# Projections and FFN products as pairs of 64-row tiles, in a new order over the slots

## The diff under test

The projections of q and k are computed together, as are the two halves of v, of the first FFN product and of the second. One operand tile of 128 rows is split into rows 0 to 63 and 64 to 127. In phase 0 product A takes its upper rows and product B its lower rows, in turn, into two banks; in phase 1 each takes the other half and adds to its bank. A phase is a piece of a slot. The transposes of the FFN turn 64 rows at a time into both banks. Evictions of the FFN read both banks in one instruction. The pieces stand at other slots, and the FFN of a half runs later, so that part of it falls into the next batch. The high parts of q and k are made by GpSimd, no longer by ScalarE. The queue of DMAs, GpSimd's order and the end of the kernel follow from that order.

```diff
...
-        bankA, bankB = bank("bankA"), bank("bankB")
+        pair_banks = st_.enter_context(nc.psum_tensor("pair_banks", [128, 2, 512], F32))
+        bankA, bankB = pair_banks[:, 0], pair_banks[:, 1]
...
+        def in_halves(tile):
+
+            return tile[:].rearrange("p (i c) -> p i c", i=2)
+
+        def in_quarters(tile):
+
+            return tile[:].rearrange("p (k r t) -> p r k t", k=NT, r=2)
+
+        TURNED = pair_banks[:, :, 0:HALF].rearrange("p r (k t) -> p r k t", k=NT)
...
+            def high_q(b, ct):
+                pool.wait_ge(q_masked, b * 2 + (ct + 1))
+                pool.tensor_tensor(carrier[0:1, 10:11], minus_half[0:1, 0:1], minus_half[0:1, 0:1], ALU.mult)
+                pool.tensor_copy(q_hi[:], qf[:]).then_inc(q_hi_done, 1)
+
+            def high_k(b, ct):
+                pool.wait_ge(k_masked, b * 2 + (ct + 1))
+                pool.tensor_tensor(carrier[0:1, 11:12], minus_half[0:1, 0:1], minus_half[0:1, 0:1], ALU.mult)
+                pool.tensor_copy(k_hi[:], kf[:]).then_inc(k_hi_done, 1)
+
+            def parts_of_q(b, ct):
+                high_q(b, ct)
+                split_q(b, ct)
...
-            def high_hT(h):
-                act.wait_ge(h_T, h + 1)
-                act.wait_ge(ffn_in, h * 2)
-                act.activation(hT_hi[:], bankA[:], ACT.Copy).then_inc(hT_hi_done, 1)
+                act.activation(in_quarters(hT), TURNED, ACT.Copy).then_inc(hT_copied, 1)
 
             def copy_v(b, i):
-                act.wait_ge(v_proj, b * 2 + (i + 1))
+                act.wait_ge(v_proj, b)
                 wait(act, v_ready, b * NG)
-                act.activation(v_biased[:, 2 * i:2 * i + 2], bankB[:].rearrange("p (s c) -> p s c", s=2), ACT.Copy)\
+                act.activation(v_biased[:, 2 * i:2 * i + 2], pair_banks[:, i].rearrange("p (s c) -> p s c", s=2), ACT.Copy)\
                    .then_inc(v_copied, 1)
 
             def exp_scores(h):
@@ -824,18 +873,17 @@
                 act.activation(escore[:], hU[:, PAD:PAD + E_], ACT.Exp, bias=neg_top[:], accum_out=esum[:])\
                    .then_inc(escore_done, 1)
 
-            def copy_hU(h, n, bank=bankB):
-
-                act.wait_ge(ffn_in, h * 2 + (n + 1))
-                if n == 0:
-                    wait(act, z_done, h)
-                start = PAD + n * FHALF
-                act.activation(hU[:, start:start + FHALF], bank[:, 0:FHALF], ACT.Copy).then_inc(hU_done, 1)
+            def copy_hU(h):
+
+                act.wait_ge(ffn_in, h + 1)
+                wait(act, z_done, h)
+                act.activation(hU[:, PAD:].rearrange("p (i c) -> p i c", i=2), pair_banks[:, :, 0:FHALF], ACT.Copy)\
+                   .then_inc(hU_done, 1)
...
-                    if n == (3 if first else 1) and not last:
-                        high_q(b + 1, 0)
-                    if n == (1 if first else 3) and not last:
-                        high_k(b + 1, 0)
-                    if n == 9 and not last:
-                        high_k(b + 1, 1)
-                    if n == 10 and not last:
-                        high_q(b + 1, 1)
...
             def add_ffn(h, odd):
                 dve.wait_ge(ffn_out, h + 1)
                 wait(dve, y_stored, h * 16)
-                dve.tensor_tensor(y[:], bankB[:], xp_of(odd), ALU.add).then_inc(y_done, 1)
+                dve.tensor_tensor(in_halves(y), pair_banks[:, :, 0:HALF], in_halves(xp_odd if odd else xp), ALU.add)\
+                   .then_inc(y_done, 1)
...
+            def take_pair(*evictions):
+
+
+                for s, value in pair_free:
+                    wait(pe, s, value)
+                pair_free[:] = evictions
+
+            def row_tiles(phase, places, terms, half, value, done):
+
+
+                if phase == 1:
+                    pe.wait_ge(half, value)
+                for n, (lhs, rhs) in enumerate(terms):
+                    for r in range(2):
+                        i = r ^ phase
+                        rows = slice(r * 64, r * 64 + 64)
+                        mm = pe.matmul(places[i], lhs(i, rows), rhs(i, rows), start=(phase == 0 and n == 0),
+                                       stop=(phase == 1 and n == len(terms) - 1), skip_group_check=True)
+                        if phase == 0 and n == len(terms) - 1 and r == 1:
+                            mm.then_inc(half, 1)
+                        if phase == 1 and n == len(terms) - 1 and done[i] is not None:
+                            mm.then_inc(done[i], 1)
...
+            def project_qk(b, ct, phase):
+
+
+                if phase == 0:
+                    pe.wait_ge(xn_split, b * 2 + 2)
+                    pe.wait_ge(ctx_split, b * 2 + 2)
+                    take_pair((q_biased, b * 2 + ct + 1), (k_biased, b * 2 + ct + 1))
+                cols = slice(ct * 128, (ct + 1) * 128)
+                sides = (((wq_hi, wq_lo), (xn_hi, xn_lo)), ((wk_hi, wk_lo), (ctx_hi, ctx_lo)))
+                terms = [(lambda i, rows, c=c, a=a: sides[i][0][a][rows, c, cols], lambda i, rows, c=c, r=r: sides[i][1][r][rows, c])
+                         for c in range(NC) for a, r in ((0, 0), (0, 1), (1, 0))]
+                row_tiles(phase, (bankA, bankB), terms, qk_half, b * 2 + ct - 1, (q_proj, k_proj))
+
+            def project_v(b, phase):
+
+
+                if phase == 0:
+                    pe.wait_ge(ctx_split, b * 2 + 2)
+                    take_pair((v_copied, b * 2))
+                else:
+                    pe.wait_ge(v_half, b)
+                for j in range(2):
+                    for n, (c, x, w) in enumerate((c, x, w) for c in range(NC)
+                                                  for x, w in ((ctx_hi, wv_hi), (ctx_hi, wv_lo), (ctx_lo, wv_hi))):
+                        for r in range(2):
+                            i = r ^ phase
+                            rows = slice(r * 64, r * 64 + 64)
+                            tile = slice((2 * i + j) * 128, (2 * i + j + 1) * 128)
+
+                            mm = pe.matmul(pair_banks[:, i, j * C:(j + 1) * C], x[rows, c, tile], w[rows, c],
+                                           start=(phase == 0 and j == 0 and n == 0), stop=(phase == 1 and n == 3 * NC - 1),
+                                           skip_group_check=True)
+                mm.then_inc(v_proj if phase else v_half, 1)
...
+            def turn_rows(src, done):
+
+
+                pe.matmul(pair_banks[:, 0, 0:64], wq_hi[0:64, 0, 0:128], wq_hi[0:64, 0, 0:64], start=True, stop=True)
+
+                for k in range(NT):
+                    for r in range(2):
+                        rows = slice(r * 64, r * 64 + 64)
+                        mm = pe.transpose(pair_banks[:, r, k * 64:(k + 1) * 64], src[rows, k * 128:(k + 1) * 128],
+                                          ident[rows, rows])
+                mm.then_inc(done, 1)
+
             def transpose_h(h):
                 pe.wait_ge(h_done, h + 1)
-                take("A", hT_copied, h + 1)
-                transpose4(bankA, lambda k: h_sb[:, k * 128:(k + 1) * 128], h_T)
+                take_pair((hT_copied, h + 1))
+                turn_rows(h_sb, h_T)
+
+            def transpose_z(h):
+                pe.wait_ge(z_done, h + 1)
+                take_pair((zT_copied, h + 1))
+                turn_rows(z, z_T)
+
+            def ffn_first(h, phase):
+
+
+                if phase == 0:
+                    pe.wait_ge(hT_split, h + 1)
+                    pe.wait_ge(wu_split, NT)
+                    take_pair((hU_done, h + 1))
+                terms = [(lambda i, rows, k=k, a=a: a[rows, k * 128:(k + 1) * 128],
+                          lambda i, rows, k=k, r=r: r[rows, k, i * FHALF:(i + 1) * FHALF])
+                         for k in range(NT) for a, r in ((hT_hi, wu_hi), (hT_hi, wu_lo), (hT_lo, wu_hi))]
+                row_tiles(phase, (bankA[:, 0:FHALF], bankB[:, 0:FHALF]), terms, ffn_first_half, h + 1, (ffn_in, None))
+
+            def ffn_second(h, phase):
+
+
+                if phase == 0:
+                    pe.wait_ge(zT_split, h + 1)
+                    pe.wait_ge(v2_split, NT)
+                    take_pair((y_done, h + 1))
+                terms = [(lambda i, rows, k=k, a=a: a[rows, k * 128:(k + 1) * 128],
+                          lambda i, rows, k=k, r=r: r[rows, k, i * HALF:(i + 1) * HALF])
+                         for k in range(NT) for a, r in ((zT_hi, v2_hi), (zT_hi, v2_lo), (zT_lo, v2_hi))]
+                row_tiles(phase, (bankA[:, 0:HALF], bankB[:, 0:HALF]), terms, ffn_second_half, h + 1, (ffn_out, None))
...
+                    if n == 7 and not (first or last):
+                        transpose_z(hW)
+                    if n == 14 and not (first or last):
+                        transpose_z(hX)
+
                     if not two_pairs(n, last):
                         maxima(b, n, 1, first, last)
                         exp_pair(b, g, s, 1, last)
                         maxima(b, n, 2, first, last)
 
-                    if n == 0 and not first:
```

(213 more changed lines are left out.)

199 lines of the change are left out of this document (95 added, 104 removed).

## What the kernel has to compute

```python
# per batch; SIZE = 256 channels, T = S = 512, HEADS = 16, HEAD_DIM = 16
q = Wq @ layernorm(x) + bq;  k = Wk @ ctx + bk;  v = Wv @ ctx + bv
dot = mask * (q^T k) / 4 - (1 - mask) * 1e6        # per head
x = x + tanh(g_xattn) * ((softmax(dot) * mask) v)
h = layernorm(x)                                   # rows of 512
sc = h @ Wr^T                                      # 32 experts
g = softmax(sc), kept at the two best, divided by their sum + 1e-8
out = sum_s g_s (h U_s) V_s                        # rank 16 per expert
x = x + tanh(g_ffn) * out * (0.9 + 0.2 * g @ sigmoid(attr @ Wa))
```

## The kernel as it stood

| what | value |
|---|---|
| median of three runs | 593.61 us (591.87 to 598.06) |
| the profiled execution's own time | 594.12 us |
| its span in the trace | 592.0 us |
| PE (TensorE matmul) busy | 541.4 us, 91% |
| PEld (weight loads) busy | 281.1 us, 47% |
| DVE (VectorE) busy | 459.6 us, 78% |
| ACT (ScalarE) busy | 383.4 us, 65% |
| POOL (GpSimd) busy | 315.2 us, 53% |
| mean DMA rate | 130 GB/s |
| share of the chain that ended last on PE | 71% |

### Its profile

One profiled execution on the slowest core, in us unless ns is written; L12 is line 12 of the kernel. 1 busy time (PEld: TensorE's weight loads), 2 busy tenths in 40 slices (PEclk: granted clock), 3 DMA queues, 4 the chain that ended last, 5 costly groups with the idle time before them and its releaser, 6 DMA issues.

```text
span 592.0 us, 11231 instructions
## 1 busy us (share of the span) xinstructions
PE 541.4 (91%) x3149; PEld 281.1 (47%) x3149; DVE 459.6 (78%) x1071; ACT 383.4 (65%) x502; POOL 315.2 (53%) x501
## 2 busy tenths in 40 slices
PE   3468999999989999999999999999999999999957
PEld 2434344445535455445544454545544554444426
DVE  5478688788777888798788887888888788887544
ACT  4304478866776677766777668666877666666730
POOL 2325248875583648665595539564785537232220
PEclk9756799999999999999999999999999999999988
DMA  6494556465243634455244544373252634410100
GB/s 196 154 273 122 165 174 212 120 159 177 60 168 87 200 112 152 110 149 202 61 173 136 190 101 139 102 197 132 87 175 80 194 69 150 100 54 3 38 1 35
DMA packets 47661, 77.17 MB, mean 130 GB/s; under 512 B 10008, under 2 KB 11320, under 8 KB 47628
## 3 DMA queue, kind: packets, MB, share of 16 engines
q1 hardware_dynamic: 47596, 76.76, 43.4%
q10 hardware_dynamic: 32, 0.01, 0.0%
HBM read 46.70 MB, written 30.03 MB: 130 GB/s over the span
## 4 chain that ended last, share of the span: by engine, by line
PE 71%; DVE 9%; issue 6%; POOL 5%; ACT 4%; SPq 2%; DMA 2%; ACTq 0%; DVEq 0%; POOLq 0%
PE pv_bank L1378 17%; PE max_banks L1349 16%; PE bankB L1307 10%; PE exp_banks L1367 9%; DVE neg_max L974 5%; PE bankB L1397 3%; ACT probs L760 3%; PE bankA L1384 2%; PE bankB L1401 2%; PE bankB L1398 2%; PE bankB L1426 2%; PE bankB L1427 1%; PE bankB L1428 1%; POOL kf L627 1%; DVE pv_T_sb L1007 1%
## 5 line engine op out<-in xcount | busy, mean ns | idle before, releaser
L974 DVE TENSOR_REDUCE neg_max<-max_banks 128x1 f32<-128x512 f32 x512 | 324.4, 681 | 85.5 <-PE max_banks L1349 84.4
L760 ACT ACTIVATE probs<-exp_banks 128x1024 f32<-128x1024 f32 x248 | 254.3, 1026 | 109.5 <-PE exp_banks L1367 104.0
L1349 PE MATMUL max_banks<-ka,qa 52*128 52x512 f32 x512 | 154.3, 515 | 17.0 <-DVE neg_max L974 13.5
L1349 PEld LDWEIGHTS max_banks<-ka,qa 52*128 52x128 f32 x512 | 60.1, 190 | 166.9 <-DVE neg_max L974 143.1
L1378 PE MATMUL pv_bank<-probs,v_ext 128*32 128x512 f32 x1024 | 138.1, 612 | 0.9 <-ACT probs L760 0.9
L1367 PE MATMUL exp_banks<-qa,ka 54*128 54x512 f32 x496 | 112.2, 418 | 3.6 <-ACT probs L760 2.5
L615 POOL TENSOR_TENSOR z<-hU,gs 128x512 f32<-128x512 f32 x15 | 15.9, 1061 | 90.3 <-DVE gs L1069 90.3
L1367 PEld LDWEIGHTS exp_banks<-qa,ka 54*128 54x128 f32 x496 | 48.9, 187 | 16.6 <-ACT probs L760 6.8
L1378 PEld LDWEIGHTS pv_bank<-probs,v_ext 128*32 128x32 f32 x1024 | 20.2, 108 | 46.9 <-issue 45.1
L589 POOL TENSOR_TENSOR carrier<-minus_half 1x1 f32<-1x1 f32 x30 | 5.5, 185 | 66.5 <-DVE rsum L1009 66.5
L1397 PE MATMUL bankB<-wu_hi,hT_hi 128*128 128x272 f32 x120 | 34.5, 316 | 0.0
(11 more groups left out here) (203 smaller groups left out, 880.4 us busy)
## 6 DMA issues: line engine op xcount, KB each, us to landing
ka<-k_parts SPq DMA_DIRECT2D x64, 192.0 KB
qa<-q_parts SPq DMA_DIRECT2D x64, 192.0 KB
k_parts<-k_hi SPq DMA_DIRECT2D x16, 512.0 KB, 2.9
q_parts<-q_hi SPq DMA_DIRECT2D x16, 512.0 KB, 4.0
x_sb<-in_x SPq DMA_DIRECT2D x8, 512.0 KB, 5.5
ctx_sb<-in_ctx SPq DMA_DIRECT2D x8, 512.0 KB, 3.4
k_parts<-k_lo SPq DMA_DIRECT2D x16, 256.0 KB, 3.0
q_parts<-q_lo SPq DMA_DIRECT2D x16, 256.0 KB, 4.1
```

What stands on the lines that cost most here:

```text
L760: act.activation(probs[:, s % 2, 2 * p:2 * p + 2], banks, ACT.Exp).then_inc(exp_done, 1)
L974: dve.tensor_reduce(neg_max[:, g % 2, u:u + 1], max_bank_of(g, 2 * m + e)[:], AX_X, ALU.max, negate=True).then_inc(max_done, 1)
L1349: pe.matmul(max_bank_of(g, v)[:], qa[rows, g, p, tt * 128:(tt + 1) * 128], ka[rows, g, p], start=True, stop=True).then_inc(max_logits, 1)
```

## On the chip

The kernel now needs 3.6% less time.

The changed kernel takes 572.35 us (median of four runs, 569.98 to 574.35) against 593.92 us before: a ratio of 0.9636 with a 95% interval of 0.9589 to 0.9683, so 21.6 us or 3.6% faster. The profiled execution took 571.92 us, with a span of 570.1 us.

The account below looks back on a forecast made before the run. The prediction took TensorE to bound the kernel; removing tile crossings saves 6.4 us a batch, 48 us over seven and a half batches, less 20 us counted back, net -28, giving 566 us, range 548 to 597.

Parts of the forecast that it names:

- The main cause: Where 64-row tiles and full products alternate, TensorE pays 0.20 us entering a full product and 0.20 us leaving it.
- The price: Both switches around a piece in each of 16 slots: 16 x 0.40 = 6.4 us a batch.
- a pair costs no more than one full matmul: Projections, FFN and transposes: a pair of 64-row tiles runs in one full matmul's time, so columns don't grow.
- The feared 0.17 us for a pair: Pairs with 256 or 272 columns take 0.17, not 0.12 us, giving back 45 us: 611 us; chance of slower 0.13.
- The 20 us: Counted back from the 48 us gain for VectorE's closeness, waits from bursts and new order, and GpSimd copies; net -28.
- VectorE's nearness: TensorE would need 63.9 us a batch, close to VectorE's 60.7, whose maxima free max-logit banks; part of 20 us.
- waits of the new order: Bursts and the new order of pieces cost waits; part of the 20 us counted back, no size of its own.
- four more GpSimd copies: GpSimd takes four more copies a batch; part of the 20 us counted back, no size of its own.
- the reading that TensorE alone bounded the kernel before: In one batch of the steady part TensorE is busy 70.26 of 72 us, VectorE 60.73; the waits nearly all TensorE.
- A window of 72 us: Profile window taken as one batch of the steady part, with TensorE busy 70.26 us of it.
- The sum of 48 us: Crossing gain of 6.4 us a batch over seven and a half batches, before 20 us are counted back.
- the theory of VectorE's limit: Follow-up theory: VectorE took back half the crossings' gain; with halved maxima the changed kernel falls to 540 to 555 us.

## Looking back

### Why the prediction was right

The prediction was 566 us with a range of 548 to 597 us; 572.35 us came. The direction and its cause hold; the gain was forecast as 28 us and was 21.6. Point by point:

The main cause: TensorE pays some 0.2 us each time it goes from row tiles of 64 to full tiles of 128 rows and again on the way back, and the change takes both crossings out of nearly every slot. With all products and transposes put back to full tiles, and everything else of the change kept, the kernel took 595.93 us (ratio 1.0039 to the kernel before); with the pairs of row tiles it takes 572.35. The first max logits behind a piece advance the chain by 0.43 us with full tiles and by 0.23 with pairs, and a piece of 12 products takes 1.61 us with full tiles and 1.42 with pairs. The Trainium skill says, in "TensorEngine Tiling (Array Packing)", section "Key Properties", that changing the tiling mode drains TensorE. The traces agree so far as a crossing costs 0.2 us; that TensorE is drained there no run shows by itself.

The price was forecast as 0.40 us a slot in 16 slots. Measured, with VectorE's reductions cut to half in both kernels, it is 0.38 us in the 14 slots that hold a product, 5.3 us a batch. Over seven and a half batches that would be 40 us and not 48. The four transposes gained nothing: they take 0.4 us more a batch. They now stand two to a slot, each with nine small instructions instead of four, and one of the two slots loses 0.25 us when ScalarE's evictions of q, k and v are halved.

That a pair costs no more than one full matmul held also for few columns: 12 pairs with 256 columns took 1.42 us. The feared 0.17 us for a pair, which would have given 611 us, did not come.

What failed is the count of what comes back. The 20 us were laid to VectorE's nearness, waits of the new order and four more GpSimd copies. VectorE's nearness took nothing from the gain: with half of each reduction left out the kernel before fell from 592.98 to 570.72 us and the changed one from 572.35 to 551.53 us, and a batch in the middle got 1.9 and 1.7 us shorter. So the reading that TensorE alone bounded the kernel before failed too. VectorE's mean busy time hid bursts of small work ahead of its reductions, behind which TensorE waited for a free bank, as here in the kernel before:

```profile
306.63 0.50 PE L1349 MATMUL max_banks<-ka,qa 52*128 52x512 f32 x1 [0.69 <-DVE neg_max L974]
```

The copies of the high parts on GpSimd did not cost but saved: with them back on ScalarE the kernel took 577.53 us.

What was given back instead, in a batch in the middle and with halved reductions: 1.4 us in three slots and 0.4 us in the transposes. In one of the three (0.6 us) the chain runs over a small VectorE instruction that stands still until a GpSimd instruction ends; it takes 1.2 us there and took 0.19 us in the kernel before. In the two others (0.8 us) ScalarE's evictions of q, k and v hold 0.3 us, since halving them won that much; the rest is argued from the chain. The last batch gave back 4.2 us more, from its start to the end of the kernel. That part was in no term of the prediction: the new order runs the FFN later, so the last batch holds eleven pieces of products and not eight, and with full tiles in the new order it took 84.2 us against 77.4 before. The clock was in no term either: the granted clock was lower than before at both ends of the changed kernel (0.81 against 0.86 from 40 us to the second batch, 0.90 against 0.93 from the start of the last one), and what that cost isn't measured by itself.

The scaling was loose as well. A window of 72 us was taken for a batch, which lasts 65.1 us, so TensorE was busy in 63.8 of 65.1 us. The sum of 48 us over seven and a half batches counted a first batch that won 2.3 us and a last that lost; the six between them won 23.8 us. That a deduction of about the right size was made for reasons that did not hold is luck: of some 40 us at the measured price, 21.6 were left.

### What to carry to other kernels

Look at what the first matmul of a group costs against its followers, and at the first one behind the group: where small row tiles and full tiles alternate, each switch has a price, and splitting a full product into two row halves that run as pairs in two banks removes it without more columns. Count the slots in which both neighbours really become alike, and the fringes, where reordered work piles up. Test a supposed limit on both kernels: halving VectorE's reductions brought the changed kernel to the time that the theory of VectorE's limit had forecast, and made the kernel before about as much faster (22 us against 21), so VectorE explained none of the difference.

### What the hardware showed that was not expected

A small VectorE instruction can stand still until a GpSimd instruction ends. In the changed kernel a VectorE instruction with 32 columns (eaw, two inputs), 0.19 us in all 16 uses before, takes up to 1.21 us in some. VectorE and then GpSimd in its timeline, in slot 5:

```profile
263.62 1.20 DVE L1110 SCALAR_TENSOR_TENSOR eaw<-epick,aw 128x32 f32<-128x32 f32 x1
264.75 0.08 DVE L1110 DVE_READ_ACCUMULATOR eaw<-epick,aw 128x1 f32 x1
```

```profile
262.24 2.53 POOL L587 TENSOR_TENSOR v_biased<-v_biased,bv_sb 128x512 f32<-128x512 f32 x2
```

GpSimd's two additions to v end at 264.77 us, and VectorE's instruction at 264.82. VectorE's reduction out of a bank at 262.62 us, beside the first addition, keeps its 0.68 us. The chain of waits runs over the standing instruction:

```profile
263.62 0.06 DVE eaw L1110
263.68 1.08 issue
264.75 0.08 DVE eaw L1110
```

The next maxima come late, and TensorE idles 0.95 us for them in slot 6 (4.99 us, against 4.11 with half reductions, where the instruction is stretched as well, and 3.54 in the shortest slots):

```profile
266.58 0.49 PE L1470 MATMUL max_banks<-ka,qa 52*128 52x512 f32 x1 [0.95 <-DVE neg_max L1031]
```

The kernel with full tiles in the new order has it too (0.19 to 1.21 us for that instruction, slot 6 at 4.85 us), so it comes with the order and not with the row tiles. A VectorE cast of 16 columns (neg_max_parts) does the same in the changed kernel with its transposes as full tiles: it starts 0.11 us behind a GpSimd subtraction (hT_lo), takes 1.21 us and ends 0.03 us behind it. In the changed kernel it starts 0.07 us ahead of the same subtraction and takes 0.17 us. The slot of this cast takes 4.46 us with the stretch and 3.54 without, so there the effect on a slot is 0.9 us. The kernel before has the stretch too, but milder: its cast at 255.26 us takes 0.62 us and ends 0.04 us behind a GpSimd multiplication with the mask (qf).

The Trainium skill says in "SBUF — State Buffer", section "Who interferes with whom", that VectorE and GpSimd share a port pair, that a VectorE instruction with two SBUF inputs contends with a GpSimd instruction that reads SBUF, and that the order of issue decides which of them blocks. The end times of eaw, which has two inputs, agree. No run moved the GpSimd additions away, so its effect on the whole time isn't measured by itself.
